# Layer 3 subtracts its row maxima on TensorE and takes its exponential from PSUM, like layer 1 does

## The chip, the cores and the metric

The kernel runs on one core of one Trainium2 chip. The metric is the device time of one execution in microseconds (us). The kernel before took 3059.12 us (median of 3 runs, 3057.17 to 3061.39). A core has the engines TensorE (PE in the profile, with its weight loads as PEld), VectorE (DVE), ScalarE (ACT), GpSimd (POOL) and SyncE (SP, which here only issues transfers). Each engine runs its own list of instructions in the order in which they were written and waits on semaphores for the others.

## The reference

Sixteen graphs of 512 nodes with 128 features pass through four attention layers. Before each one the features are normalized and clipped at zero. The last layer is the one that the change touches:

```python
Wh = jnp.einsum('bnf,of->bno', h, W)
f = Wh @ a1
g = Wh @ a2
e = jax.nn.leaky_relu(f[:, :, None] + g[:, None, :], negative_slope=0.2)
e = jnp.where(adj > 0, e, NEG_INF)
attention = jax.nn.softmax(e, axis=2)
h_prime = jnp.einsum('bij,bjo->bio', attention, Wh)
return jax.nn.elu(h_prime)
```

Layer 0 has four kinds of scores on one head, layer 1 has four heads whose scores need a relu over pairs of nodes for every hidden unit (by far the most work), layer 2 has eight heads.

## The kernel before, in words

Each of the 16 batches passes through three stages, "early" (layer 0 and the projections of layer 1), "middle" (the scores and attention of layer 1) and "late" (layers 2 and 3). The stages of three batches run side by side: while batch k is in its middle stage, batch k+1 is early and batch k-1 is late. So one "period" of the trace holds one of each stage.

Within a stage every engine has several chains of steps, written as generators: for example `adds`, `row_turn`, `late_scores` and `late_attends` on PE, `relus`, `take`, `row_exp`, `late_relus`, `late_exps` and `late_copies` on ACT, `relus`, `mirror`, `row_mask` and `late_max` on DVE. A table, `PLACES`, gives every step a place, and `merged` writes the steps of all chains in the order of place plus `PERIOD` times the stage's number. The table holds numbers, but they only set the order on each engine; the waits on semaphores set the time. `DVE_HEADS` says for each of the 104 first rounds of relus of layer 1 how many of the four heads DVE computes; ACT computes the others (lines 762 and 993).

Layer 1's middle stage goes by 16 groups of 32 nodes (q = 0 to 15). The rows that are left get shorter by 32 columns a group: 512, 480, 448, ... 32. For every group eight rounds of relus are written to a ring (`relu_s`, room for about six of the widest rounds), and `adds` on PE multiplies them into one of two banks; `take` on ACT empties a bank. `row_turn` on PE turns a group's scores and, with a small bfloat16 product (`max_rows`, `less_max`), subtracts the row maxima, so that `row_exp` on ACT (L790) takes the exponential straight from PSUM as it copies. The maxima for this are split on POOL into three bfloat16 parts (L672 to L676), turned by one product on PE, and copied by ACT (L782).

Layer 3 works on four tiles of 128 rows (n = 32 to 35 of the chains that layer 2 begins). For each: PE makes the scores (`late_scores`, `mask_l`, `parts_l`), ACT reads them with a relu into one of four slots of `ul` (L813), DVE adds the leaky part and finds the row's maximum (`late_max`, L890), ACT takes the exponential in place with the maximum as its bias (L825), PE turns the tile (L1160), ACT copies it to `pl_t` (L833) and PE multiplies it with the values (`attend`). DVE then divides (L1100, L1102), and `final` makes the output. All turns of layers 1, 2 and 3 share one PSUM bank, `turn_bank`, in the order of `TURN_FRONT`.

## Time and profile before

| | |
|---|---|
| median of 3 runs | 3059.12 us |
| the profiled execution: its time | 3059.67 us |
| the profiled execution: its span, first to last instruction | 3057.9 us |
| busy in the span: PE, DVE, ACT, POOL | 87%, 88%, 90%, 7% |
| mean granted clock of TensorE | 0.968 |

Busy time is the time in which at least one instruction of the engine was being executed, so instructions that overlap at their ends are not counted twice. The three large engines are nearly equal in it. What a saving on one of them is worth therefore has to be read from single stretches of a period, and from who waits for whom there. In the trace's rows a float32 product appears as two instructions, so "x16" there is "x8" in the program.

### The profile page before, as it was taken

The numbers are of one execution on the slowest core, as the hardware profiler recorded it, in microseconds if no ns is written. First come the engines' busy times: TensorE is split into PE (matmuls) and PEld (weight loads), VectorE is DVE, ScalarE is ACT, GpSimd is POOL, SyncE is SP. The second block draws the span as 40 slices with busy tenths as digits, with TensorE's granted clock in tenths as the row PEclk, the third lists the DMA queues.
The fourth block names the chain that finished last, engine by engine and source line by source line (L and its number), as shares of the span: only waits on it lengthen the run. The fifth ranks groups of instructions, "written<-read, shape, count | busy, mean of one in ns | idle before, by whom it ended". The sixth has DMA issues, their size and how long they took to land. (4 is left out here: it accounts for less than half of the span.)

```text
span 3057.9 us, 90955 instructions
## 1 busy us (share of the span) xinstructions
PE 2662.5 (87%) x34317; PEld 1385.6 (45%) x34317; DVE 2698.5 (88%) x8643; ACT 2766.0 (90%) x6194; POOL 218.0 (7%) x664
## 2 busy tenths in 40 slices
PE   4889898998989898998988989888898989988775
PEld 2353453535435353544535345353543536344343
DVE  4789989998999999999998999989999899997865
ACT  1889989999999999999898999989999899999955
POOL 1000000101000010000001000010000001000000
PEclk9999999999999999999999999999999999999987
DMA  1000000000000000000000000000000000000000
GB/s 38 1 27 1 19 13 19 13 2 20 12 19 13 15 16 2 19 13 19 13 13 9 11 19 13 19 13 1 20 12 19 13 15 17 2 2 13 1 13 4
DMA packets 30495, 39.59 MB, mean 13 GB/s; under 512 B 3048, under 2 KB 19824, under 8 KB 30064
## 3 DMA queue, kind: packets, MB, share of 16 engines
q1 hardware_dynamic: 30064, 33.78, 3.3%
q8 instruction: 279, 4.57, 0.6%
q14 instruction: 152, 1.25, 0.1%
HBM read 21.19 MB, written 4.19 MB: 8 GB/s over the span
## 5 line engine op out<-in xcount | busy, mean ns | idle before, releaser
L1134 PE MATMUL bank<-relu_s,slot_w 128*32 128x512 f32 (+3 forms) x16384 | 1106.1, 404 | 17.7 <-ACT relu_s L762 5.9
L762 ACT ACTIVATE relu_s<-y4b,y_biasb 128x512 f32<-128x512 f32 (+12 forms) x1640 | 814.7, 609 | 27.2 <-PE bank L1134 26.5
L762 ACT ACTIVATE relu_s<-y4a,y_biasa 128x512 f32<-128x512 f32 (+12 forms) x1640 | 812.3, 604 | 14.2 <-PE bank L1134 12.9
L1134 PEld LDWEIGHTS bank<-relu_s,slot_w 128*32 128x32 f32 x16384 | 429.9, 111 | 526.2 <-issue 250.0
L993 DVE TENSOR_SCALAR relu_s<-y4a,y_biasa 128x192 f32<-128x192 f32 (+12 forms) x1688 | 513.6, 373 | 23.2 <-PE bank L1134 12.5
L993 DVE TENSOR_SCALAR relu_s<-y4b,y_biasb 128x192 f32<-128x192 f32 (+12 forms) x1688 | 514.0, 373 | 7.6 <-PE bank L1134 7.6
L890 DVE CUSTOM_DVE_ANT_0 ul<-ul,bank 128x512 f32<-128x512 f32 x576 | 383.1, 679 | 79.4 <-ACT ul L813 75.0
L822 ACT ACTIVATE ul<-ul,nmaxl 128x512 f32<-128x512 f32 x512 | 386.0, 776 | 1.6 <-DVE nmaxl L890 1.5
L813 ACT ACTIVATE ul<-bank 128x512 f32<-128x512 f32 x576 | 347.4, 635 | 12.4 <-PE bank L1134 11.6
L1088 DVE SCALAR_TENSOR_TENSOR acc<-ul,rinvl,acc 128x512 f32<-128x512 f32 x448 | 332.3, 742 | 1.2
L1134 PE MATMUL bank<-h_te,h_ak 128*128 128x512 f32 x512 | 282.7, 637 | 47.8 <-DVE score L926 32.9
L1134 PE MATMUL bank<-parts_l,pick 128*128 128x512 bf16 x576 | 226.9, 394 | 74.6 <-DVE nmaxl L890 73.1
L1296 PE MATMUL bank<-ident,e 128*128 128x128 f32 x1024 | 206.9, 283 | 34.8 <-ACT p_t L790 31.2
L1134 PE MATMUL bank<-pick_c,parts_l 128*128 128x512 bf16 x576 | 226.1, 392 | 0.0
L1296 PEld LDWEIGHTS bank<-ident,e 128*128 128x128 f32 x1024 | 143.6, 140 | 125.8 <-issue 87.8
L790 ACT ACTIVATE p_t<-bank 128x512 f32<-128x512 f32 x256 | 157.1, 614 | 34.1 <-PE bank L1134 31.1
L1134 PE MATMUL bank<-max_rows,less_max 128*128 128x128 bf16 x1024 | 187.7, 219 | 0.0
L1134 PE MATMUL bank<-hw,pl_t 128*128 128x129 f32 (+1 forms) x1024 | 154.2, 296 | 35.0 <-ACT pl_t L833 31.2
L1020 DVE CUSTOM_DVE_ANT_0 e<-e,bank 128x512 f32<-128x512 f32 x256 | 173.7, 678 | 10.4 <-PE bank L1134 3.9
L1134 PEld LDWEIGHTS bank<-hw,pl_t 128*128 128x128 f32 x1024 | 135.9, 203 | 60.6 <-ACT pl_t L833 50.7
L926 DVE COPY_PREDICATED score<-is_kind,bank 128x512 f32<-128x512 uint8 x180 | 132.0, 733 | 31.8 <-issue 16.9
L1134 PEld LDWEIGHTS bank<-h_te,h_ak 128*128 128x128 f32 x512 | 80.8, 190 | 158.3 <-DVE score L926 60.0
(215 smaller groups left out, 3500.5 us busy)
## 6 DMA issues: line engine op xcount, KB each, us to landing
h_ak<-in_adj SPq DMA_DIRECT2D x16, 1024.0 KB, 5.4
x_in<-in_x SPq DMA_DIRECT2D x16, 256.0 KB, 2.8
mask_l<-mask_1a SPq DMA_DIRECT2D x8, 512.0 KB, 4.2
out<-x_out SPq DMA_DIRECT2D x16, 256.0 KB, 2.3
mask_l<-mask_1b SPq DMA_DIRECT2D x8, 512.0 KB, 3.3
wa_quad<-in_L_gnn_Wa SPq DMA_DIRECT2D x16, 0.1 KB
w_sb<-in_L_gnn_W SPq DMA_DIRECT2D x3, 64.0 KB
ak_row<-in_L_gnn_a SPq DMA_DIRECT2D x4, 0.5 KB
```

What stands on the lines that cost most here:

```text
L762: s.activation(relu_at(r, h), y4[odd][:, h, GROUP * q:NODES], ACT.Relu, bias=y_bias[odd][:, h, r:r + 1]).then_inc(relu_act, 1)
L790: s.activation(p1_t[:, q % PER_TILE, :, :].rearrange("p t i -> p (t i)"), turn_bank[:, :], ACT.Exp, scale=-1.0).then_inc(row_copied, 1)
L813: s.activation(ul[:, n % USLOTS, :], z_bank[n % 2][:, :], ACT.Relu, scale=lift(SLOPE2 if layer == 2 else SLOPE3)).then_inc(relul_ready, 1)
L822: ins = s.activation(u, u, ACT.Exp, scale=-1.0, bias=nmaxl[:, n:n + 1], accum_out=rsuml[:, n:n + 1])
L890: return v_.tensor_tensor_reduce(to, lifted, u, -slope, BIG, ALU.add, ALU.min, nmax)
L926: v_.copy_predicated(score, is_kind[:, n - 1, t, :], bank[:, :]).then_inc(free, 1)
L993: v_.tensor_scalar(relu_at(r, h), y4[odd][:, h, GROUP * q:NODES], y_bias[odd][:, h, r:r + 1], 0.0, ALU.add, ALU.max).then_inc(relu_dve, 1)
L1020: v_.tensor_tensor_reduce(e1[:, q, :], e1[:, q, :], mask_bank[:, :], -1.0, BIG, ALU.add, ALU.min, nmax1[:, q:q + 1]).then_inc(masked, 1)
L1088: v_.scalar_tensor_tensor(to, u, rinvl[:, n:n + 1], to, ALU.mult, ALU.add).then_inc(acc_ready, 1)
L1134: return T.matmul(o, l, r, start=start, stop=stop, skip_group_check=True)
L1296: T.transpose(turn_bank[:, tile(t)], e1[:, q, tile(t)], ident[:, :])
```

## The change

In layer 3 the exponential no longer runs in place before the turn. POOL splits the maxima of all four tiles at once (five small steps, `split_max`), PE turns them with one product (a new use "max3" of `turn_bank`), ACT copies them to `maxl_rows`, and each of the four turns of `ul` becomes four transposes and four small products (`turn_less`, the code of `row_turn`). ACT's four copies to `pl_t` become exponentials with the same operands; its four in-place exponentials are gone. Layer 2 stays as it was. DVE computes three heads fewer a batch and ACT three more (rounds 19, 49 and 85, whose rows are 448, 320 and 192 wide). The whole table `PLACES` has other numbers, so the order on every engine is another one.

```diff
-DVE_HEADS = (1, 2, 1, 2, 2, 2, 2, 1, 2, 2, 2, 2, 1, 2, 2, 1, 2, 2, 2, 3, 2, 3, 2, 2, 2, 2, 2, 2, 2, 2, 2, 1,
+DVE_HEADS = (1, 2, 1, 2, 2, 2, 2, 1, 2, 2, 2, 2, 1, 2, 2, 1, 2, 2, 2, 2, 2, 3, 2, 2, 2, 2, 2, 2, 2, 2, 2, 1,
...
-        "late_attends": (55.634, 62.904, 73.757, 86.317, 105.558, 111.086, 121.501, 121.502, 146.561, 157.204,
-            157.205, 157.903, 157.904, 159.018, 159.019, 163.128),
+        "late_attends": (63.931, 64.921, 82.271, 90.407, 112.63, 119.38, 123.908, 126.546, 157.984, 160.674,
+            164.043, 164.044, 165.381, 165.382, 169.469, 169.47, 172.464),
...
+                yield
+                pool.wait_ge(maxl_ready, k * ITEMS + ITEMS)
+                since(pool, turn_ready, TURN_USES.upto(k - 1, "max3"))
+                pool.sem_inc(pool_passed, 1)
+                split_max(nmaxl[:, ITEMS2:ITEMS], maxl_b[:, :], maxl_rest[:, :], maxl_split, 5 * k)
+
+            def split_max(of, to, rest, semaphore, count):
+                high, middle, low = [to[:, PER_TILE * part:PER_TILE * (part + 1)] for part in range(3)]
+
+                def own(n, ins):
+                    ins.then_inc(semaphore, 1)
+                    if n < 5:
+                        pool.wait_ge(semaphore, count + n)
+                        pool.sem_inc(pool_passed, 1)
+                own(1, g.tensor_copy(high, of))
+                own(2, g.tensor_tensor(rest, of, high, ALU.subtract))
+                own(3, g.tensor_copy(middle, rest))
+                own(4, g.tensor_tensor(rest, rest, middle, ALU.subtract))
+                own(5, g.tensor_copy(low, rest))
...
             def late_exps(k):
-                for n in range(ITEMS):
+                for n in range(ITEMS2):
                     yield
                     act.wait_ge(maxl_ready, k * ITEMS + n + 1)
                     u = ul[:, n % USLOTS, :]
-                    if n < ITEMS2:
-                        ins = s.activation(u, u, ACT.Exp, scale=-1.0, bias=nmaxl[:, n:n + 1],
-                                           accum_out=rsuml[:, n:n + 1])
-                    else:
-                        ins = s.activation(u, u, ACT.Exp, scale=-1.0, bias=nmaxl[:, n:n + 1])
-                    ins.then_inc(expl_ready, 1)
+                    s.activation(u, u, ACT.Exp, scale=-1.0, bias=nmaxl[:, n:n + 1],
+                                 accum_out=rsuml[:, n:n + 1]).then_inc(expl_ready, 1)
 
             def late_copies(k):
                 for layer in (2, 3):
+                    if layer == 3:
+                        yield
+                        act.wait_ge(turn_ready, TURN_USES.upto(k, "max3"))
+                        s.copy(maxl_rows[:, :], turn_bank[:, 0:P]).then_inc(turn_free, 1)
                     for t in range(TILES):
                         yield
                         act.wait_ge(turn_ready, TURN_USES.upto(k, f"pt{layer}.{t}"))
-                        s.copy(pl_t[:, :, :].rearrange("p t i -> p (t i)"), turn_bank[:, :]).then_inc(turn_free, 1)
+                        to = pl_t[:, :, :].rearrange("p t i -> p (t i)")
+                        if layer == 2:
+                            s.copy(to, turn_bank[:, :]).then_inc(turn_free, 1)
+                        else:
+                            s.activation(to, turn_bank[:, :], ACT.Exp, scale=-1.0).then_inc(turn_free, 1)
...
+            def turn_less(src, which, maxima):
+                for t in range(TILES):
+                    T.transpose(turn_bank[:, tile(t)], src[:, tile(t)], ident[:, :])
+                    ins = mm(turn_bank[:, tile(t)], less_max[:, which, :].broadcast_to([P, P]), maxima, False, True)
+                return ins
...
             def late_attends(k):
                 for layer in (2, 3):
                     for t in range(TILES):
-                        n = H2 * t + H2 - 1 if layer == 2 else ITEMS2 + t
+                        if layer == 3 and t == 0:
+                            yield
+                            pe.wait_ge(maxl_split, 5 * k + 5)
+                            bank_free(pe, TURN_FRONT, TURN_FREE, "late", "max3", k)
+                            mm(turn_bank[:, 0:P], maxl_b[:, :], ident_b[:, :]).then_inc(turn_ready, 1)
                         yield
                         if layer == 2:
-                            pe.wait_ge(acc_ready, k * ITEMS2 + n + 1)
+                            pe.wait_ge(acc_ready, k * ITEMS2 + H2 * (t + 1))
                         else:
-                            pe.wait_ge(expl_ready, k * ITEMS + n + 1)
+                            pe.wait_ge(turn_free, TURN_USES.upto(k, "max3"))
                         bank_free(pe, TURN_FRONT, TURN_FREE, "late", f"pt{layer}.{t}", k)
-                        turn(turn_bank, acc2[:, t % 2, :] if layer == 2 else ul[:, n % USLOTS, :]).then_inc(turn_ready, 1)
+                        if layer == 2:
+                            turn(turn_bank, acc2[:, t % 2, :]).then_inc(turn_ready, 1)
+                        else:
+                            turn_less(ul[:, (ITEMS2 + t) % USLOTS, :], t, maxl_rows[:, :]).then_inc(turn_ready, 1)
```

How the order moves is shown at three places of one batch in the middle of the program. The first is PE where layer 3's first tile is turned (`ul`). Before, the turn stands ahead of the last tile's scores (`mask_l`, `parts_l`), with the other tiles' turns among the adds (`relu_s,slot_w`):

```order
L1160 MATMUL bank<-ident,ul 128x128 x4
L1134 MATMUL bank<-y_rowa,p_t 32x33 x64
L1134 MATMUL bank<-relu_s,slot_w 32x128 x8
L1134 MATMUL bank<-mask_l,ident_b 128x512
L1134 MATMUL bank<-parts_l,pick 128x512
L1134 MATMUL bank<-pick_c,parts_l 128x512
L1134 MATMUL bank<-w_sb,h_te 128x128 x4
L1134 MATMUL bank<-hw,pl_t 128x129 x4
L1160 MATMUL bank<-ident,ul 128x128 x4
L1134 MATMUL bank<-relu_s,slot_w 32x128 x24
```

The same place after the change, from the last tile's scores to the first turn of `ul`:

```order
L1150 MATMUL bank<-pick_c,parts_l 128x512
L1150 MATMUL bank<-mask_1a,spread 128x512
L1150 MATMUL bank<-parts_1a,pick 128x512
L1150 MATMUL bank<-relu_s,slot_w 32x128 x32
L1150 MATMUL bank<-relu_s,slot_w 32x96 x32
L1150 MATMUL bank<-y_rowa,p_t 32x33 x64
L1150 MATMUL bank<-ident_b,maxl_b 128x128
L1150 MATMUL bank<-w_sb,h_te 128x128 x4
L1150 MATMUL bank<-mask_1a,spread 128x512
L1150 MATMUL bank<-parts_1a,pick 128x512
L1308 MATMUL bank<-ident,ul 128x128
L1150 MATMUL bank<-maxl_rows,less_max 128x128
```

All four tiles' scores now stand ahead of the first turn, and between the last score and the product that turns the maxima (`maxl_b`) stand 64 adds, one product with `mask_1` and `parts_1`, and one of layer 1's attentions (`y_rowa,p_t`).

The second place is ACT in the same stretch. Before, its four in-place exponentials (`ul<-ul,nmaxl`) stand between relus of the next batch (`y4b`):

```order
L825 ACTIVATE ul<-ul,nmaxl 128x512
L743 COPY sve<-bank 128x16
L762 ACTIVATE relu_s<-y4b,y_biasb 128x512 x3
L813 ACTIVATE ul<-bank 128x512
L747 COPY y_rowb<-bank 128x16x32
L813 ACTIVATE ul<-bank 128x512
L833 COPY pl_t<-bank 128x512
L762 ACTIVATE relu_s<-y4b,y_biasb 128x512 x2
L825 ACTIVATE ul<-ul,nmaxl 128x512
```

After:

```order
L825 ACTIVATE ul<-bank 128x512
L774 ACTIVATE relu_s<-y4b,y_biasb 128x512 x3
L784 COPY e<-bank 128x128
L774 ACTIVATE relu_s<-y4b,y_biasb 128x512 x5
L841 CAST maxl_rows<-bank 128x128
L786 ACTIVATE e<-bank,y_lifta 128x96
L759 COPY y_rowb<-bank 128x16x32
L849 ACTIVATE pl_t<-bank 128x512
L774 ACTIVATE relu_s<-y4b,y_biasb 128x512 x2
```

The exponentials in place are gone, the copy of the turned maxima (`maxl_rows`) is new, and eight relus of the next batch stand ahead of it where there were three ahead of the second last tile's relu.

The third place is PE at the end of the stretch, at the first adds of the next batch (`32x512`). After the change they follow the last turn of `ul` at once, and a layer 1 product, the last attention and a turn of layer 1 stand behind them; before, all of that stood ahead of them:

```order
L1150 MATMUL bank<-maxl_rows,less_max 128x128
L1150 MATMUL bank<-relu_s,slot_w 32x512 x8
L1150 MATMUL bank<-mask_1a,spread 128x512
L1150 MATMUL bank<-parts_1a,pick 128x512
L1150 MATMUL bank<-hw,pl_t 128x129 x4
L1308 MATMUL bank<-ident,e 128x128
L1150 MATMUL bank<-max_rows,less_max 128x128
```

From the first scores of layer 3 to those first adds PE has, in the program before, 6 turns of layer 1 (24 pairs of a transpose and a small product), 4 attentions of layer 3 and 5 products with `mask_1`; after the change it has 2 turns of layer 1, 3 attentions and 4 such products there, and in addition the 16 small products and the turn of the maxima. On ACT the same stretch loses 4 exponentials of layer 1, 3 relus and the output's exponential, which now stand behind it.

## Rows read from the trace of the kernel before

**Rows 1.** The page's busy times of each engine over the span.

```profile
PE 2662.5 (87%) x34317; PEld 1385.6 (45%) x34317; DVE 2698.5 (88%) x8643; ACT 2766.0 (90%) x6194; POOL 218.0 (7%) x664
```

**Rows 2.** The output's first step, first and last start, whole span and end.

```profile
L1112 DVE TENSOR_SCALAR x_out<-x_norml x16: 411/418/426, 403.5 to 3052.7; 128x512 f32<-128x512 f32 x16
...
L1112 DVE TENSOR_SCALAR x_out<-x_norml x2: 420/423/426, 2939.4 to 3052.7; 128x512 f32<-128x512 f32 x2
```

**Rows 3.** Busy us (and instructions) by stretch: PE, PEld, DVE, ACT, POOL; clock.

```profile
1314.00:1465.00 151.00, 135.25 (x1446) 62.80 (x1448) 141.72 (x440) 146.97 (x331) 9.65 (x27) 0.97 0.05 16
1465.00:1500.00 35.00, 34.17 (x746) 26.55 (x742) 31.18 (x111) 29.20 (x66) 3.43 (x13) 1.00 0.02 6
```

**Rows 4.** Who waited for whom from 1465 to 1500 us: ACT (total, times, longest).

```profile
ACT pl_t L833 <- PE bank L1160: 1.5, 2, 1.2
ACT max_rows L782 <- PE bank L1134: 1.5, 2, 0.8
ACT p_t L790 <- PE bank L1134: 1.3, 2, 1.1
```

**Rows 5.** Groups of ACT's instructions: busy time, mean of one, idle before.

```profile
L825 ACT ACTIVATE ul<-ul,nmaxl 128x512 f32<-128x512 f32 x64 | 45.8, 719 | 0.2 <-DVE nmaxl L890 0.2
...
L833 ACT COPY pl_t<-bank 128x512 f32<-128x512 f32 x128 | 78.8, 615 | 35.8 <-PE bank L1160 35.8
...
L790 ACT ACTIVATE p_t<-bank 128x512 f32<-128x512 f32 x256 | 157.1, 614 | 34.1 <-PE bank L1134 31.1
...
L782 ACT CAST max_rows<-bank 128x128 bf16<-128x128 f32 x64 | 17.7, 277 | 26.4 <-PE bank L1134 26.4
...
L762 ACT ACTIVATE relu_s<-y4a,y_biasa 128x448 f32<-128x448 f32 x112 | 65.9, 661 | 6.8 <-PE bank L1134 6.7
...
L762 ACT ACTIVATE relu_s<-y4a,y_biasa 128x320 f32<-128x320 f32 x136 | 67.1, 627 | 0.0
...
L762 ACT ACTIVATE relu_s<-y4a,y_biasa 128x192 f32<-128x192 f32 x104 | 39.1, 470 | 0.0
```

**Rows 6.** The same widths of relus on DVE.

```profile
L993 DVE TENSOR_SCALAR relu_s<-y4a,y_biasa 128x448 f32<-128x448 f32 x144 | 54.7, 444 | 0.7 <-PE bank L1134 0.7
...
L993 DVE TENSOR_SCALAR relu_s<-y4a,y_biasa 128x192 f32<-128x192 f32 x152 | 36.1, 311 | 0.0
```

**Rows 7.** PE in order of time: a turn with small products, later a plain one.

```profile
1471.78 0.27 PE L1296 MATMUL bank<-ident,e 128*128 128x128 f32 x1
...
1472.46 0.38 PE L1134 MATMUL bank<-mask_l,ident_b 128*128 128x512 bf16 x1
...
1490.67 0.60 PE L1160 MATMUL bank<-ident,ul 128*128 128x128 f32 x4
1491.11 0.38 PE L1134 MATMUL bank<-mask_1b,spread 128*128 128x512 bf16 x1
...
1492.94 0.22 PE L1134 MATMUL bank<-ident_b,max_b 128*128 128x128 bf16 x1
1493.09 0.66 PE L1134 MATMUL bank<-relu_s,slot_w 128*32 128x32 f32 x48
```

**Rows 8.** POOL in order of time: one split of four maxima (first and last step).

```profile
1485.86 0.19 POOL L672 CAST max_b<-nmax 128x4 bf16<-128x4 f32 x1 [2.21 <-DVE nmax L1020]
...
1487.33 0.19 POOL L676 CAST max_b<-max_rest 128x4 bf16<-128x4 f32 x1 [0.17 <-POOL max_rest L675]
```

**Rows 9.** ACT in order of time at the very end, last batch's layer 3.

```profile
3042.96 0.60 ACT L813 ACTIVATE ul<-bank 128x512 f32<-128x512 f32 x1 [0.67 <-PE bank L1134]
3043.45 0.58 ACT L833 COPY pl_t<-bank 128x512 f32<-128x512 f32 x1
```

**Rows 10.** ACT waiting for PE's adds behind the stretch (ring full).

```profile
1522.80 1.23 ACT L762 ACTIVATE relu_s<-y4a,y_biasa 128x448 f32<-128x448 f32 x2 [1.31 <-PE bank L1134]
```

**Rows 11.** PE in the stretch: cover for the chain of the maxima.

```profile
1478.90 1.30 PE L1134 MATMUL bank<-y_rowb,p_t 128*32 128x33 f32 x128
...
1483.62 2.84 PE L1134 MATMUL bank<-relu_s,slot_w 128*32 128x128 f32 x112
```

More of the change, by code:

```diff
@@ L173 @@
+        "final last": (145.863,),
     },
     "dve": {
[L175 to L181 removed]
@@ L257 @@
 TURN_USES = Uses([what for layer in (2, 3) for what in
-                  [f"turn{layer}", *(f"pt{layer}.{t}" for t in range(TILES))]])
+                  [f"turn{layer}", *(["max3"] if layer == 3 else []), *(f"pt{layer}.{t}" for t in range(TILES))]])
 VALUE_USES = Uses([what for layer in (2, 3) for what in
@@ L594, in _ @@
                 if part:
[L595 removed]
+                    pool.wait_ge(const_step, 12 + 6 * part)
                 one_where_zero(pick1[:, :, :], -H1 * part, [[-1, H1], [0, GROUP]]).then_inc(const_step, 1)
```

243 lines of the change are left out of this document (115 added, 128 removed), and 77 rows, old and new, of tables (DVE_HEADS, PLACES).

## The prediction

> **What bounds the kernel now.** I read the busy times of the engines first [rows 1]. They are nearly equal (2766 us for ACT, 2698 for DVE, 2662 for PE), so they name no bound. Next, the starts of the output's first step: 14 periods lie between the outputs of batch 0 and batch 14, (2939.4 - 403.5) / 14 = 181.1 us each [rows 2], and behind them a drain of 113 us in which only the last batch's late work runs. Then one period cut in two [rows 3]. From 1314 to 1465 us ACT is busy for 147.0 of 151 us and PE for 135.3: there ACT sets the pace. From 1465 to 1500 us, where layer 3's tiles and most turns of layer 1 stand, it is the other way round: PE is busy for 34.2 of 35 us, ACT for 29.2. The waits of that stretch say the same: of the 5.8 us in which ACT is idle there, 1.5 + 1.5 + 1.3 = 4.3 us are its three longest waits, all for PE [rows 4], while PE is idle for 0.8 us in all. So a period is an ACT-bound part and a PE-bound part, and the change touches both: it takes exponentials from ACT in the PE-bound part, gives PE more products there, and gives ACT relus in the ACT-bound part.
>
> **ACT's account, a batch.** Gone are four exponentials, 45.8 / 64 = 0.716 us each [rows 5]: -2.86. Three relus are added: 65.9 / 112 = 0.588, 67.1 / 136 = 0.493, 39.1 / 104 = 0.376 [rows 5]: +1.46. One 128x128 copy is added, like L782's, 17.7 / 64 = 0.28. The four exponentials from PSUM cost what the copies cost (157.1 / 256 = 0.614 against 78.8 / 128 = 0.616 [rows 5]): 0. Sum: -1.12 us. I use busy time per instruction rather than the mean of one, because instructions overlap at their ends, and ACT's busy time and waits together make up the period.
>
> **A rule against this saving.** The row gives 0.716 us for an exponential from SBUF to SBUF, ends counted once [rows 5]. The Trainium skill ("VectorE: DVE Perf Modes", the TRN2 errata) prices a ScalarE instruction from SBUF at 224 cycles plus its columns, (224 + 512) / 1.2 GHz = 0.613 us, an estimate from that page. By it the four would give 2.45 us and the net would be -0.71 a batch, 6 us less saved in all. The row is of this kernel with its neighbours running, so the sum goes by the row.
>
> **DVE's account.** Three relus less: 54.7 / 144 = 0.38 and 36.1 / 152 = 0.24 for the widest and the narrowest, about 0.3 between them: -0.9 us [rows 6]. I count this at nothing, since ACT and PE set the parts of the period; it helps if DVE is late for PE.
>
> **PE's account.** A turn with small products takes 1472.46 - 1471.78 = 0.68 us, a plain one 1491.11 - 1490.67 = 0.44 [rows 7]: four times 0.24 = +0.96. The turn of the maxima costs 1493.09 - 1492.94 = 0.15 [rows 7]. Sum: +1.11 us a batch, in the part where PE is the bound. If nothing else moved this would be paid in full. But the order moves more: ahead of the next batch's first adds PE loses four turns of layer 1 (2.7 us), one attention and one product with `mask_1`, so the stretch gets shorter by about 2 to 3 us, not longer. That work is not gone, it stands behind the first adds. Whether it is free there is the open question. For it: PE has 151 - 135.3 = 15.7 us of room in the ACT-bound part [rows 3]. Against it: the first 25 us behind the stretch are not such room, for ACT waited 1.31 us for PE's adds at 1522.8 [rows 10]. I take it as free, since only the first of the ACT-bound part is tight, and keep +1.11 as the bound from above.
>
> **POOL and the new chain.** The last tile's relu and maximum are followed by five steps on POOL, 1487.33 + 0.19 - 1485.86 = 1.66 us [rows 8], then the product and the copy. POOL is busy 7% of the span [rows 1], so its own time is hidden. PE waits at the turn of the maxima, and behind it are all its adds. What covers it: between the last score and that product PE has 64 adds, one product with `mask_1` and one attention. 56 such adds took 2.84 us and the attention 1.30 us [rows 11], so there are at least 4.1 us of cover, for a relu (0.60 [rows 9]), a maximum (about as long) and 1.66 us, some 3 us. It is covered by about 1 us if ACT and DVE come at once. I count it at 0; uncovered it costs at most the 1.66 us a batch.
>
> **The drain.** In the last batch nothing hides the chain. Before, the last tile's relu ran from 3042.96 to 3043.56 and the first copy of `pl_t` began ahead of its end, at 3043.45 [rows 9]. Now the first exponential needs that relu, a maximum (0.7, an estimate: like the relu it passes 512 columns), the split (1.66), the product and the copy (0.15 + 0.28, with hand-overs about 0.6), and the first turn with its products (0.68): 3043.56 + 3.64 = 3047.2, that is 3.75 us later. Each of the three other turns is 0.24 us longer: +0.72. Sum: +4.5 us.
>
> **The sum.** The exponentials of 15 batches lie beside other batches' work, those of the last in the drain; the relus are those of 16. ACT: 15 x (-1.12) + 1.46 = -15.3. With the drain, -15.3 + 4.5 = -10.8. The profiled execution took 3059.67 us, 0.55 above the median of the three runs: 3048.9 on its own footing, 3048.3 on the median's. I predict 3049.
>
> **The rivals.** (1) *PE's stretch stays the bound and the work put behind it is not free.* Then ACT's exponentials lay under PE's time anyway, and the period grows by PE's +1.11: 3059.7 + 15 x 1.11 + 4.5 = 3081. For it: ACT already waits 4.3 us or more for PE in this stretch [rows 4], and the wait at 1522.8 [rows 10]. Against it: ACT may use the freed time for relus of the next batch, and the new order has it further ahead (eight relus of it ahead of the copy of the maxima). It decides as soon as PE is busy without a gap from layer 3's scores to the third group's adds. If ACT's three relus are also paid in its own part, the time is 3081 + 16 x 1.46 = 3104; I keep that as unlikely, for then DVE's relief would be worth nothing either.
> (2) *The saving and the added work cancel.* ACT's freed time turns into more waiting for PE, the relus are covered by what DVE gives back, and only the drain is left: 3059.7 + 4.5 = 3064.2. For it: the same waits [rows 4].
> (3) *The chain of the maxima is not covered.* PE stands at the turn of the maxima for up to 1.66 us a batch: 3049 + 15 x 1.66 = 3074. It decides when ACT or DVE is over 1 us late for the last tile.
> (4) *POOL's added steps hold up DVE.* The first and the last step of a split took 0.19 us each while DVE worked [rows 8], so neither seems to have been held up. If DVE lost the time of five such steps, that is 5 x 0.19 = 0.95 us a batch, and at most 3049 + 15 = 3064. The Trainium skill ("SBUF — State Buffer", two separate sides) has such a rule: GpSimd and a DVE instruction with two SBUF inputs exclude each other for a whole instruction.
> (5) *The new order is simply better than the account.* If the three relus fall into waits that ACT has anyway, the full 2.86 us a batch is saved: 3059.7 - 15 x 2.86 + 4.5 = 3021. That is the lower bound.
>
> **How the numbers follow.** A measurement of this kernel tells 0.2% (6.1 us) from no change. My forecast together with (5) holds 0.50, nearly all faster; (1) 0.20, slower; (2) and (4) 0.20, mostly within 0.2%; (3) 0.10, slower. So faster 0.50, same 0.20, slower 0.30. The range goes from the bound of (5), 3021, to rival (1), 3081, and leaves the worse form of (1) and lucky orders out. For the faster case by itself I expect 3035 to 3053.
>
> **What would show it.** In the new profile: the outputs 180.3 us apart rather than 181.1; the group of 64 exponentials gone, ACT's busy time 15 to 20 us less and DVE's about 14 less; ACT's waits for PE in the layer 3 stretch not above 5.8 us of idle time; PE busy in that stretch still above 95% but the stretch shorter; hardly any wait of PE for POOL; the last 113 us about 4.5 longer. The forecast is wrong if PE waits for the split in most periods, or if ACT's waits for PE's adds behind the stretch grow from 1.3 us to 3 or more.

## The result, and the profile after

The changed kernel took 3075.1 us in the median of 8 runs (3066.7 to 3080.0), beside 3058.1 us for the kernel before (8 runs, 3051.9 to 3065.3): a ratio of 1.0044 with a 95% interval of 1.003 to 1.0059. Five more runs on another occasion gave 3071.6 (ratio 1.0047, 1.0035 to 1.0059). All 13 together have the median 3073.0, 14.3 above the 3058.7 of all runs of the kernel before. (The ratios here and below are estimates over all runs of a group and not quotients of its medians, which for the first eight is 1.0056.) The forecast of 3049 had the wrong sign: the change costs about 14 us. The measured time does lie inside the stated range of 3021 to 3081, near its slow end, but the forecast gave slower only 0.30 and faster 0.50. Two executions below, one of `heads_alone` (5278 us) and the profiled one of `no_small` (5821 us), took far longer than all others of their kernels and are in no median and no ratio.

The profiled execution (3066.7 us) is the fastest of the 13, which matters below. Its busy times answer to [rows 1], and the starts of the output's first step to [rows 2]:

```profile
PE 2653.9 (87%) x34291; PEld 1398.8 (46%) x34589; DVE 2676.5 (87%) x8595; ACT 2753.0 (90%) x6194; POOL 259.8 (8%) x745
```

```profile
L1128 DVE TENSOR_SCALAR x_out<-x_norml x16: 417/422/427, 412.0 to 3060.3; 128x512 f32<-128x512 f32 x16
...
L1128 DVE TENSOR_SCALAR x_out<-x_norml x2: 426/426/427, 2936.1 to 3060.3; 128x512 f32<-128x512 f32 x2
```

ACT is busy for 13 us less than before, and the outputs are (2936.1 - 412.0) / 14 = 180.3 us apart, the number forecast; in the second profiled execution of the same kernel (3075.0 us) they are (2943.6 - 410.7) / 14 = 180.9 us apart. In the first one the output of batch 14 thus did come earlier. The last output came later: 124.2 us lie between the last two outputs, where there were 113.3.

Since the place of the output's steps in the order moved too, I measure by a fixed point, the start of PE's last add of group 15. In the last batch it went from 2940.0 to 2931.3 (-8.7 us); from there to the last output it was 112.8 us and is 129.0 (+16.3). This stretch I call the drain. In the second profile it is 129.9 us, but the last add starts at 2938.8, only 1.2 us earlier than before. Cut at the last adds of batches 0, 14 and 15 and at the last output, the first profile differs from the kernel before by +2.1, -9.1, -1.7 and +16.3 us, the second by +1.2, +0.5, -2.9 and +17.1 (behind the output both have 0.5 less). So the drain's loss is in both profiles and the gain of 9.1 us in the periods in only one. The new order also has the adds earlier than other work of their batch, which makes the piece ahead of them shorter and the drain longer. From the last add of batch 14 to the last output it takes 280.9 us before and 295.5 and 295.2 after: +14.6 and +14.2, as much as the whole change costs.

The two stretches of one period that answer to [rows 3] (columns: stretch, length, busy us and instructions of PE, PEld, DVE, ACT and POOL, granted clock, DMA share, GB/s), 2 us later because the batch is:

```profile
1316.00:1467.00 151.00, 134.57 (x1480) 63.82 (x1496) 140.75 (x438) 147.67 (x332) 10.93 (x28) 0.98 0.05 16
1467.00:1502.00 35.00, 33.31 (x722) 25.53 (x723) 31.08 (x109) 28.61 (x65) 4.88 (x17) 1.00 0.01 4
```

Nothing has tipped over: the first is still ACT's and the second PE's. ACT's groups, to be read beside [rows 5] (busy us, mean ns of one, idle time before):

```profile
L774 ACT ACTIVATE relu_s<-y4a,y_biasa 128x448 f32<-128x448 f32 x120 | 70.4, 664 | 0.3 <-PE bank L1150 0.3
...
L849 ACT ACTIVATE pl_t<-bank 128x512 f32<-128x512 f32 x64 | 38.3, 598 | 63.1 <-PE bank L1150 62.3
...
L841 ACT CAST maxl_rows<-bank 128x128 bf16<-128x128 f32 x16 | 4.1, 258 | 7.8 <-PE bank L1150 7.8
```

Each item costs what the account said (0.598 us for an exponential from PSUM, 0.26 for the copy, and the 64 exponentials in place are gone). What is new stands in the last column: ACT is idle for 63.1 us ahead of the 64 exponentials, where it was idle for 35.8 us ahead of twice as many copies. (Of the 63.1 us 12.1 belong to the last batch alone, of the 35.8 it is 3.4.)

The end of the drain by stretch, first of the kernel before, then of the changed one:

```profile
3043.00:3058.00 15.00, 6.31 (x48) 5.16 (x46) 4.66 (x15) 5.15 (x9) 0.00 (x0) 0.88 0.06 18
```

```profile
3020.00:3031.00 11.00, 5.72 (x25) 4.94 (x24) 3.00 (x15) 0.60 (x1) 1.67 (x4) 0.50 0.01 1
3031.00:3039.00 8.00, 5.65 (x20) 2.18 (x19) 1.55 (x5) 2.96 (x5) 0.44 (x2) 0.59 0.00 0
3039.00:3065.00 26.00, 14.05 (x66) 11.30 (x65) 5.03 (x15) 3.88 (x7) 0.97 (x5) 0.54 0.03 10
```

The granted clock was 0.88 while the last tiles ran, and is 0.54, nearly all of it at 1.2 GHz. It was at half ahead of the last tiles in both kernels. Cut where it changed, first the kernel before, then the changed one:

```profile
3028.00:3040.90 12.90, 8.46 (x31) 5.44 (x32) 1.98 (x7) 2.70 (x5) 1.57 (x6) 0.50 0.01 1
3040.90:3054.50 13.60, 7.96 (x54) 5.89 (x54) 5.76 (x17) 6.58 (x12) 0.00 (x0) 1.00 0.00 0
```

```profile
3037.50:3040.90 3.40, 1.35 (x6) 0.23 (x4) 2.08 (x6) 1.19 (x2) 0.13 (x1) 1.00 0.00 0
3040.90:3064.00 23.10, 13.98 (x65) 11.30 (x65) 3.80 (x11) 3.28 (x6) 0.84 (x5) 0.50 0.03 11
```

Before, it came back for the last tiles; now it comes back at 3037.5 us and falls again at 3040.9, while PE stands still from 3039.1 to 3042.5. ACT's and PE's rows of that stretch (start, duration, what it waited for) show what that does:

```profile
3039.10 0.60 ACT L825 ACTIVATE ul<-bank 128x512 f32<-128x512 f32 x1 [0.44 <-PE bank L1150]
3042.82 0.27 ACT L841 CAST maxl_rows<-bank 128x128 bf16<-128x128 f32 x1 [3.12 <-PE bank L1150]
3044.78 0.60 ACT L849 ACTIVATE pl_t<-bank 128x512 f32<-128x512 f32 x1 [1.69 <-PE bank L1150]
3048.83 0.60 ACT L849 ACTIVATE pl_t<-bank 128x512 f32<-128x512 f32 x1 [3.46 <-PE bank L1150]
...
3056.93 0.60 ACT L849 ACTIVATE pl_t<-bank 128x512 f32<-128x512 f32 x1 [3.46 <-PE bank L1150]
```

```profile
3042.49 0.29 PE L1150 MATMUL bank<-ident_b,maxl_b 128*128 128x128 bf16 x1 [3.43 <-POOL maxl_b L679]
3045.43 2.09 PE L1150 MATMUL bank<-hw,pl_t 128*128 128x129 f32 x8 [0.69 <-ACT pl_t L849]
```

PE stands for 3.43 us for POOL's split. Then each tile passes through turn, exponential and attention one after the other, since all share one bank, and takes 3048.83 - 3044.78 = 4.05 us. Before it took 2.27, with this copy for the third tile and the next for the fourth:

```profile
3048.03 0.59 ACT L833 COPY pl_t<-bank 128x512 f32<-128x512 f32 x1 [1.69 <-PE bank L1160]
3050.31 0.58 ACT L833 COPY pl_t<-bank 128x512 f32<-128x512 f32 x1 [1.69 <-PE bank L1160]
```

### The profile page after: what moved, and what is told of

Same layout as the page of the kernel before. It is cut to its first block and busy times, and to the rows that moved or that the text cites. A ratio compares the mean times of both kernels' runs of the same rounds, so it can differ in the third digit from the quotient of the medians.

```text
span 3064.9 us, 91315 instructions
## 1 busy us (share of the span) xinstructions
PE 2653.9 (87%) x34291; PEld 1398.8 (46%) x34589; DVE 2676.5 (87%) x8595; ACT 2753.0 (90%) x6194; POOL 259.8 (8%) x745
## 5 line engine op out<-in xcount | busy, mean ns | idle before, releaser
L774 ACT ACTIVATE relu_s<-y4b,y_biasb 128x512 f32<-128x512 f32 (+12 forms) x1664 | 825.6, 614 | 17.2 <-PE bank L1150 17.2
L774 ACT ACTIVATE relu_s<-y4a,y_biasa 128x512 f32<-128x512 f32 (+12 forms) x1664 | 823.0, 609 | 17.0 <-PE bank L1150 17.0
L1150 PEld LDWEIGHTS bank<-relu_s,slot_w 128*32 128x32 f32 x16384 | 423.7, 110 | 517.5 <-issue 288.2
L1009 DVE TENSOR_SCALAR relu_s<-y4a,y_biasa 128x448 f32<-128x448 f32 (+12 forms) x1664 | 509.5, 374 | 35.6 <-PE bank L1150 21.5
L1009 DVE TENSOR_SCALAR relu_s<-y4b,y_biasb 128x448 f32<-128x448 f32 (+12 forms) x1664 | 510.0, 374 | 18.6 <-PE bank L1150 18.6
L1150 PE MATMUL bank<-parts_l,pick 128*128 128x512 bf16 x532 | 210.4, 395 | 74.8 <-DVE nmaxl L906 67.8
L1150 PE MATMUL bank<-pick_c,parts_l 128*128 128x512 bf16 x547 | 214.6, 392 | 4.8 <-ACT p_t L802 3.1
L1150 PEld LDWEIGHTS bank<-hw,pl_t 128*128 128x128 f32 x1024 | 135.6, 201 | 64.1 <-issue 35.7
L1150 PE MATMUL bank<-hw,pl_t 128*128 128x129 f32 (+1 forms) x1024 | 149.3, 291 | 17.1 <-DVE x_cb L1047 4.6
L1150 PEld LDWEIGHTS bank<-parts_l,pick 128*128 128x128 bf16 x576 | 56.4, 98 | 216.1 <-DVE nmaxl L906 186.7
```

Source lines behind the costliest of these rows:

```text
L774: s.activation(relu_at(r, h), y4[odd][:, h, GROUP * q:NODES], ACT.Relu, bias=y_bias[odd][:, h, r:r + 1]).then_inc(relu_act, 1)
L1009: v_.tensor_scalar(relu_at(r, h), y4[odd][:, h, GROUP * q:NODES], y_bias[odd][:, h, r:r + 1], 0.0, ALU.add, ALU.max).then_inc(relu_dve, 1)
L1150: return T.matmul(o, l, r, start=start, stop=stop, skip_group_check=True)
```

## The experiments

Twelve kernels were run, in three groups of four, each group beside its own runs of the kernel before (medians 3059.3, 3059.1 and 3057.6 us). Differences of a few us between kernels of two groups should be read with these medians beside them.

**1. The last batch by the old way** (`last_batch_old`). In batch 15 alone the old code runs:

```diff
+                if k == BATCH - 1:
+                    return
                 yield
                 pool.wait_ge(maxl_ready, k * ITEMS + ITEMS)
...
-                for n in range(ITEMS2):
+                for n in range(ITEMS if k == BATCH - 1 else ITEMS2):
...
-                        if layer == 2:
+                        if layer == 2 or k == BATCH - 1:
                             s.copy(to, turn_bank[:, :]).then_inc(turn_free, 1)
```

> The changed kernel, except that layer 3 of the last batch alone goes the old way: exponentials in place, plain turns, copies, no split of the maxima. The order tables are those of the changed kernel. Theory A (the steady part has gained about 7 us and the time is lost in the drain, 11 us of it in layer 3's last tiles, where PE stands still for the split): the stretch from layer 3's h_tl to the last x_out falls from 33.3 us to about 22, and the whole time by about 11 us against the changed kernel, to some 3064 in the median. Theory B (the loss comes from the re-planned order in all batches, and the drain's shape in the one profile is incidental): the time falls by less than 5 us.

Measured: 3063.8 us (11 runs), ratio 1.002 (1.0011 to 1.0029), 9.1 us under the changed kernel's 3073.0. From layer 3's `h_tl` to the output it took 23.6 us, and the granted clock was 1.00 from 3045 to 3058 us. Theory A holds: this piece of the loss is in the last tiles.

**2. PE kept busy in the drain** (`warm_drain`):

```diff
+                            if k == BATCH - 1:
+                                for _ in range(14):
+                                    mm(sums_bank[0][:, :], ident_b[:, :], mask_l[:, t, :])
                             pe.wait_ge(maxl_split, 5 * k + 5)
```

> The changed kernel with 14 products of 512 columns added on PE in the last batch only, written to a bank that nobody reads any more, at the place where PE stands and waits for POOL's split of the maxima. The output is unchanged. Theory A1 (the tiles of the drain take 4.05 us each because TensorE's granted clock has fallen to half while PE waited): with PE kept busy the tiles come about 2.5 us apart and the whole is 4 to 6 us faster than the changed kernel. Theory A2 (the tiles are slow because of the longer serial chain of turn, small products, exponential and attention, whatever the clock): the tiles stay near 4 us apart and the time is the same or up to 2 us longer.

Measured: 3067.6 us (12 runs), ratio 1.0026 (1.0016 to 1.0037), 5.4 us faster than the changed kernel by doing more. The two intervals of the ratios overlap at their ends, so that this rests on the trace as much as on the time. Its last stretch, then PE's rows and ACT's:

```profile
3046.00:3066.00 20.00, 11.18 (x81) 7.80 (x79) 5.19 (x15) 3.88 (x7) 0.96 (x5) 0.98 0.04 13
```

```profile
3046.22 3.19 PE L1150 MATMUL bank<-mask_l,ident_b 128*128 128x512 bf16 x14
3049.80 0.23 PE L1150 MATMUL bank<-ident_b,maxl_b 128*128 128x128 bf16 x1 [0.40 <-POOL maxl_b L679]
...
3052.04 1.16 PE L1150 MATMUL bank<-hw,pl_t 128*128 128x129 f32 x8 [0.69 <-ACT pl_t L849]
```

```profile
3046.42 0.60 ACT L825 ACTIVATE ul<-bank 128x512 f32<-128x512 f32 x1 [0.49 <-PE bank L1150]
...
3051.39 0.60 ACT L849 ACTIVATE pl_t<-bank 128x512 f32<-128x512 f32 x1 [1.05 <-PE bank L1150]
3053.91 0.60 ACT L849 ACTIVATE pl_t<-bank 128x512 f32<-128x512 f32 x1 [1.93 <-PE bank L1150]
```

With the 14 products in the gap the granted clock is 0.98 instead of 0.54, the attention takes 1.16 us instead of 2.09 and a tile 2.52 instead of 4.05. The clock made the tiles slow (A1), not the chain's length. The rest of the chain stays: from the last relu to the first exponential 4.97 us, where there were 0.49 to the first copy [rows 9].

The other profiles go with this, but not without exception. Where PE stood for less than 0.8 us ahead of the last tiles (the kernel before, `heads_alone`, `before_no_exps`, `best_mix`, `best_warm`), the clock was full and three tiles took 6.85 us each time. Where it stood for 3.43 us (both profiles of the changed kernel, `after_old_heads`), the clock was at half and they took 12.16. Where it stood for 2.55 us with the old code in the last batch, the clock stayed full once (`last_batch_old`, 6.80 us), fell at once (`no_chain`, 10.83) and fell midway (`old_code_new_order`, 9.51). So a pause of this length does not always bring the clock down, and kernels with it differ from run to run by up to 4 us for this reason alone.

**3. The old code in the new order** (`old_code_new_order`): the kernel before with the whole table and the heads of the changed one, here one line of it, and four places added for the exponentials (147.5, 148.7, 157.5, 160.0):

```diff
-        "late_attends": (55.634, 62.904, 73.757, 86.317, 105.558, 111.086, 121.501, 121.502, 146.561, 157.204,
-            157.205, 157.903, 157.904, 159.018, 159.019, 163.128),
+        "late_attends": (63.931, 64.921, 82.271, 90.407, 112.63, 119.38, 123.908, 126.546, 160.674, 164.043,
+            164.044, 165.381, 165.382, 169.469, 169.47, 172.464),
```

> The kernel before (exponentials in place, plain turns) with the order tables and relu heads of the changed kernel; the four exponentials that these tables don't have are placed right after the maxima. Theory A (the order is good in the steady part, ACT's saving of 2.9 us a batch comes from the exponentials that are gone, the drain costs 11 us through the split): periods near 181 plus 1 to 2, that is 182 to 183 us, with a drain as before, whole time 3060 to 3085. Theory B (the re-planned order is what costs): periods no shorter than the changed kernel's by more than 0.3 us, and the drain keeps the 3.5 us that layers 1 and 2 of the last batch take longer.

Measured: 3067.8 us (7 runs), ratio 1.0031 (1.0018 to 1.0043). The heads moved with the tables, so this mixes two things; experiment 6 takes them apart. In its profile the last add of group 15 starts at 2940.8 and the drain takes 121.4 us, 8.7 more than before. Of these, 3.2 us lie between that add and layer 3's `h_tl` (94.2 us, before 90.9), the others in the last tiles, where the clock fell. The 14 periods between the adds of batches 0 and 14 are 182.4 us long in the mean, where they were 182.2, and the outputs 180.9 us apart. Theory A's 1 to 2 us longer periods are not there. Both signs of theory B are: the periods are no shorter than the changed kernel's (181.6 and 182.3), and layers 1 and 2 of the last batch take longer. But the heads alone cost as much as this whole kernel loses (experiment 6), so it does not show that the order costs anything in sum.

**4. The changed kernel with the old heads** (`after_old_heads`), shown for round 19; rounds 49 and 85 likewise:

```diff
-DVE_HEADS = (1, 2, 1, 2, 2, 2, 2, 1, 2, 2, 2, 2, 1, 2, 2, 1, 2, 2, 2, 2, 2, 3, 2, 2, 2, 2, 2, 2, 2, 2, 2, 1,
+DVE_HEADS = (1, 2, 1, 2, 2, 2, 2, 1, 2, 2, 2, 2, 1, 2, 2, 1, 2, 2, 2, 3, 2, 3, 2, 2, 2, 2, 2, 2, 2, 2, 2, 1,
```

> The changed kernel with the relu heads of the kernel before: DVE computes the relus of rounds 19, 49 and 85 again, three a batch, and ACT three fewer. If ACT's busy time sets the period, the period shrinks by up to 1.46 us, to 179.1 us, and the whole by up to 20 us; if DVE and PE are as close to the bound as their busy times suggest, DVE's 0.9 us a batch comes back and the time stays within 5 us of the changed kernel. A change in the spread from run to run (3067 to 3080 us so far) would tie that spread to DVE.

Measured: 3065.6 us (12 runs), ratio 1.0017 (1.0007 to 1.0027): 7.4 us faster than the changed kernel. It lies between the two cases written down. The drain is as long as the changed kernel's (129.6 us), so the gain is ahead of it.

**5. The new code in the old order** (`change_old_order`). Only what would block is moved:

```diff
-        "late_attends": (55.634, 62.904, 73.757, 86.317, 105.558, 111.086, 121.501, 121.502, 146.561, 157.204,
-            157.205, 157.903, 157.904, 159.018, 159.019, 163.128),
+        "late_attends": (55.634, 62.904, 73.757, 86.317, 105.558, 111.086, 121.501, 121.502, 157.5755, 158.0, 158.6751,
+            158.6752, 159.0, 159.001, 160.5, 160.6, 163.128),
```

> The code of the changed kernel under the order tables and heads of the kernel before; only layer 3's turns, the copy of the maxima and one step of DVE are moved far enough back (by up to 11 places) that the new chain can run, and POOL's split gets a place. Theory A (the four exponentials taken from ACT lie under PE's time, and PE's 1.1 us of small products a batch are paid): no faster than the kernel before outside the drain, 0 to +17 us there, with a drain 8 to 11 us longer: 3067 to 3087. Theory B (ACT's saving is real and it is the re-planned order that ate it): the steady part is 15 us or more shorter than before, and the whole time under 3055.

Measured: 3173.3 us (5 runs), ratio 1.0379 (1.0365 to 1.0394). Both theories missed by far. The waits of its periods (from 400 to 2939 us: total, times, longest) say why:

```profile
ACT pl_t L845 <- PE bank L1146: 84.5, 55, 2.8
...
ACT maxl_rows L837 <- PE bank L1146: 30.1, 13, 2.4
PE bank L1146 <- POOL maxl_b L675: 23.7, 13, 2.2
```

PE waits for the split in each of the 13 batches of this window, 1.8 us a time, and ACT for what stands behind it. With an order that does not prepare for the chain, the change costs 7 us a batch, of which PE's wait for the split is 1.8; the others were not taken apart. The run says nothing on the exponentials; it shows what the re-planned order does for the new code.

**6. The new heads in the kernel before** (`heads_alone`), the edit of experiment 4 the other way round:

```diff
-DVE_HEADS = (1, 2, 1, 2, 2, 2, 2, 1, 2, 2, 2, 2, 1, 2, 2, 1, 2, 2, 2, 3, 2, 3, 2, 2, 2, 2, 2, 2, 2, 2, 2, 1,
+DVE_HEADS = (1, 2, 1, 2, 2, 2, 2, 1, 2, 2, 2, 2, 1, 2, 2, 1, 2, 2, 2, 2, 2, 3, 2, 2, 2, 2, 2, 2, 2, 2, 2, 1,
```

> The kernel before with the heads of the changed kernel: ACT computes three more relus a batch (rounds 19, 49 and 85), DVE three fewer; nothing else. The changed kernel was 9.5 us faster with the heads of before. If that holds for the other code and order too (ACT sets the pace where these relus stand): 5 to 23 us slower than the kernel before (1.46 us of ACT by 16 batches is the upper end). If the heads only matter in the order that was planned with them: within 3 us.

Measured: 3069.5 us (4 runs, without the one named above), ratio 1.0041 (1.0027 to 1.0056): 10.4 us slower. So three relus moved from DVE to ACT cost about 0.65 us a batch in this kernel and (experiment 4) about 0.5 in the changed one, less than half and a third of their 1.46 us on ACT. In its profile ACT is busy for 2788.5 us (before 2766.0), as added:

```profile
PE 2627.0 (86%) x34002; PEld 1382.8 (45%) x34317; DVE 2685.9 (88%) x8595; ACT 2788.5 (91%) x6242; POOL 223.2 (7%) x664
```

Where the rest went shows in ACT's waits for a free place in the ring (from 400 to 2939 us), first of the kernel before, then of this one:

```profile
ACT relu_s L762 <- PE bank L1134: 34.7, 30, 2.4
```

```profile
ACT relu_s L762 <- PE bank L1134: 24.5, 30, 2.5
```

About half of the 22.5 us that ACT was given were taken out of these waits, and about as much came out as time. The price a batch is a mean over 16: in this one profile, 2.9 us of the loss lie in batch 0, 3.4 in the last and 3.8 in the 14 between.

**7. The saving without its price** (`before_no_exps`):

```diff
-                for n in range(ITEMS):
+                for n in range(ITEMS if k == BATCH - 1 else ITEMS2):
...
+                        else:
+                            s.activation(to, turn_bank[:, :], ACT.Exp, scale=-1.0).then_inc(turn_free, 1)
```

> The kernel before, whose layer 3 leaves out the four exponentials in place in all batches but the last; its four copies become exponentials at the same cost, and the maxima are not subtracted (so the softmax of layer 3 is not the reference's). Nothing is added on PE or POOL, the order of all other steps stays. It is the saving of the change without its price. If ACT's 2.86 us a batch are on the path, the time falls by 15 x 2.86 = 43 us. If they lie under PE's time in that stretch, it falls by less than 10 us.

Measured: 3051.1 us (12 runs), ratio 0.9978 (0.9968 to 0.9988): 7.9 us gained out of 43. (A turn of these 15 batches also waits for the row's maximum instead of the exponential, so the chain of a tile got shorter too, and still no more was gained.) Its profiled execution is the fastest of the 12 (3041.8 us), so its periods are not compared here, only where its idle time stands. Its page and its groups of layer 3:

```profile
PE 2613.7 (86%) x34002; PEld 1380.5 (45%) x34317; DVE 2696.6 (89%) x8643; ACT 2733.8 (90%) x6134; POOL 224.0 (7%) x664
```

```profile
L835 ACT COPY pl_t<-bank 128x512 f32<-128x512 f32 x68 | 44.2, 650 | 8.4 <-PE bank L1164 8.4
...
L837 ACT ACTIVATE pl_t<-bank 128x512 f32<-128x512 f32 x60 | 35.9, 598 | 50.1 <-PE bank L1164 48.6
```

ACT worked for 32 us less, and its idle time ahead of `pl_t` grew from 35.8 us [rows 5] to 8.4 + 50.1 = 58.5. Of the freed time 22.7 us are spent in front of the very next step of the same tile, waiting for PE. This is the direct test of the failed step: in this stretch PE gives the pace.

**8. Three repairs together** (`best_mix`): the changed kernel with the old heads, the last batch by the old way, and the first and last stages in the old order:

```diff
-        "late_attends last": (62.893, 67.301, 72.347, 91.663, 91.664, 99.486, 99.487, 100.221, 124.139, 132.959,
-            132.96, 158.88, 158.881, 158.882, 163.438, 163.439, 163.44),
+        "late_attends last": (56.843, 66.024, 66.025, 77.282, 93.302, 101.989, 101.99, 103.071, 116.0, 134.859, 134.86,
+            134.861, 134.862, 138.89, 138.891, 138.892, 138.893),
...
+                if k == BATCH - 1:
+                    return
```

> The changed kernel's steady part (new layer 3, its order tables) with what the first four runs and the traces favour: the heads of the kernel before, the old layer 3 in the last batch alone, and the first and last stages ordered by the tables of the kernel before (the last ones moved back by 4 places). If the parts add up: 3075 - 9.5 (heads) - 11.3 (last tiles) - 1.3 (prologue) - 0 to 3.5 (layers 1 and 2 of the last batch) = 3050 to 3053, 6 to 9 us under the kernel before. If the gain of the heads was chance of the first runs: 3059 to 3062.

Measured: 3051.4 us (11 runs), ratio 0.998 (0.997 to 0.9989): faster than both kernels, as the sum of the parts said. The drain is 117.5 us, 4.7 more than before, nearly all of it ahead of layer 2's `h_tl`. The 1.3 us for the prologue did not come: PE's first add starts at 90.7 us, before 88.6, in the changed kernel's profiles 90.9 and 89.9. So the sum was met in part by chance.

**9. Without the small products** (`no_small`), built on experiment 1:

```diff
-                            turn_less(ul[:, (ITEMS2 + t) % USLOTS, :], t, maxl_rows[:, :]).then_inc(turn_ready, 1)
+                            turn(turn_bank, ul[:, (ITEMS2 + t) % USLOTS, :]).then_inc(turn_ready, 1)
```

> Like last_batch_old (the changed kernel whose last batch goes the old way, 3063.8 us), but the 15 other batches turn layer 3's tiles plainly: the 16 small products with the maxima are left out, so the maxima are not subtracted in layer 3. The split, its product and the copy stay. If PE is the bound in this stretch and its 4 x 0.24 us a batch are paid in full: 14 us faster, 3049 to 3050. If they are half covered: 5 to 8 us. If they lie in waits: within 3 us.

Measured: 3057.9 us (10 runs, without the one named above), ratio 0.9997 (0.9988 to 1.0006): 5.9 us faster than experiment 1, or 4.2 when each is taken against its own group's kernel before, of the 14 us that the products occupy PE. There is no profile of it to read.

**10. Without the chain of the maxima** (`no_chain`), built on experiment 1 too:

```diff
-                if k == BATCH - 1:
+                if k > 0:
                     return
...
-                            pe.wait_ge(maxl_split, 5 * k + (5 if k < BATCH - 1 else 0))
+                            pe.wait_ge(maxl_split, 5)
```

> Like last_batch_old, but POOL splits the maxima in the first batch alone and PE no longer waits for the split in the others; each turn waits only for its own tile's maximum. PE's products and ACT's copy stay as many, so the maxima subtracted are those of the first batch (the softmax is not the reference's). It takes away the wait for the chain and POOL's 15 us of work. If the chain is covered in the steady part, as the forecast took it: within 3 us of 3063.8. If PE stands for it, up to 1.66 us a batch: 10 to 25 us faster. If POOL's steps held up DVE, a few us of that remain.

Measured: 3065.9 us (7 runs), ratio 1.0023 (1.0012 to 1.0033), not faster than experiment 1 (3063.8). In the periods the chain is covered, and POOL's five steps cost nothing that shows. Its profiled execution had the clock at half in the last tiles and experiment 1's had not, so the 2 us between them say nothing. The trace of the changed kernel agrees. POOL's last step of one split, and PE's product, which comes 1.31 us after its end (0.5 to 1.95 us in the 15 batches ahead of the last, and PE waits in none of them):

```profile
1483.92 0.19 POOL L679 CAST maxl_b<-maxl_rest 128x4 bf16<-128x4 f32 x1 [0.17 <-POOL maxl_rest L678]
```

```profile
1485.42 0.23 PE L1150 MATMUL bank<-ident_b,maxl_b 128*128 128x128 bf16 x1
```

**11. More warming** (`best_warm`):

```diff
+                    if k == BATCH - 1:
+                        for _ in range(14):
+                            mm(sums_bank[0][:, :], ident_b[:, :], spread[:, :, :, :].rearrange("p a h g -> p (a h g)"))
                     pe.wait_ge(xn_ready[1], 2 * k + n + 1)
```

> The best kernel so far (best_mix, 3051.4 us) with 14 products of 512 columns on PE ahead of each of the two turns of the normalized features in the last batch, where PE stands idle for 4 to 5 us and its granted clock has fallen to half; they write to a bank that nobody reads. If the granted clock follows what PE did in the few us before, the following steps run at full clock and the time falls by 2 to 6 us, to 3045 to 3049. If the clock does not come back, or the products end later than what PE waits for: the same or up to 3 us slower.

Measured: 3048.5 us (9 runs), ratio 0.9972 (0.996 to 0.9983). That interval overlaps with best_mix's. Its one profile is of the slowest of the 9 executions (3056.0 us) and has a drain of 118.1 us, no shorter than 117.5. From 3020 to 3036 us the clock is 0.71 instead of 0.56, but from 2940 to 2960 it is 0.66 instead of 0.72. Inconclusive; what helped in experiment 2 was filling a gap directly ahead of PE's own long serial chain.

**12. The changed kernel again** (`after_again`), unchanged:

```diff
+# the changed kernel, once more
```

> The changed kernel as it is, once more, so that the experiments can be compared with it on the same chip and its spread from run to run can be seen (8 runs so far: 3066.7 to 3080.0 us). Expected: a median of 3070 to 3077, and a profile whose drain again takes 129 us from the last adds of group 15.

Measured: 3071.6 us (5 runs, 3069.0 to 3075.8), and a drain of 129.9 us, as expected. The clock of its last 26 us is 0.56.

## Why the prediction was wrong, step by step

**What bounds the kernel: right, and then not used.** The prediction said that the stretch with layer 3's tiles is PE's and the other ACT's. Both profiles and experiment 7 bear it out.

**ACT's account: the step that failed.** Its items are right within 0.03 us each, though ACT's busy time fell by 6 us less than they add up to. The error is in "I use busy time per instruction ..., because ACT's busy time and waits together make up the period": the four exponentials leave the stretch where ACT waits for PE, the three relus enter the stretch where ACT is busy for 147 of 151 us, and the two were added as if they were one currency. By the experiments 2.86 us less of the one kind is worth 7.9 / 15 = 0.53 us a batch, and 1.46 us more of the other kind costs 7.4 / 16 = 0.46 to 10.4 / 16 = 0.65. The forecast net of -15.3 us is thus about zero.

**DVE's account.** Counted at nothing, which the runs don't separate: heads_alone contains the relief of DVE and is slower all the same.

**PE's account: mis-sized.** +1.11 us a batch was set to 0 as "free behind the first adds". The small products cost 4 to 6 us in all, 0.3 to 0.4 of their 0.96 us a batch. The bound from above (rival 1) was far too high, the value taken too low. Nor did the work put behind the first adds hold ACT up: its waits for PE's adds went from 34.7 us (400 to 2939 us) to 31.7.

**POOL and the chain in the periods: right.** Covered by about 1 us it was said; 1.31 us in the trace, and taking it away gains nothing. Rivals 3 and 4 fall.

**The drain: mis-sized, +16.3 instead of +4.5.** It splits by the starts of its steps. The last relu starts 12.06 us after layer 3's `h_tl` (3030.9 before, 3027.0 after) in both. From it to the first `pl_t`: 0.49 before, 5.68 after, +5.2 where the prediction had +3.75. The three tiles: 6.85 before, 12.16 after, +5.3 where it had +0.72. To the output's first step: 2.42 and 3.36, +0.95. Sum +11.4. With PE kept busy (experiment 2) the same three are +4.5, +0.7 and 0, together +5.2, close to the forecast: the prediction priced the drain with rows at full clock, though it made PE stand still just ahead of it.

The other 4.8 us lie ahead of layer 3's `h_tl`, and the prediction has no term for them. Nearly all of it stands between the last add and layer 2's `h_tl`: 21.2 us in the kernel before, `heads_alone` and `before_no_exps`, which have the old order, 25.9 and 26.8 in the changed kernel's, 25.6 to 28.9 in all with the new one, `best_mix` with its old last tables among them (experiment 11, with products added there, has the 28.9). What stands there is seen on ACT from the last add on (2940.0 and 2931.3), first of the kernel before, then of the changed one:

```profile
2939.93 0.60 ACT L790 ACTIVATE p_t<-bank 128x512 f32<-128x512 f32 x1 [1.15 <-PE bank L1134]
...
2941.58 0.60 ACT L790 ACTIVATE p_t<-bank 128x512 f32<-128x512 f32 x1
```

```profile
2931.12 0.60 ACT L849 ACTIVATE pl_t<-bank 128x512 f32<-128x512 f32 x1 [1.44 <-PE bank L1150]
...
2933.64 0.60 ACT L849 ACTIVATE pl_t<-bank 128x512 f32<-128x512 f32 x1 [1.54 <-PE bank L1150]
2936.17 0.60 ACT L802 ACTIVATE p_t<-bank 128x512 f32<-128x512 f32 x1 [1.93 <-PE bank L1150]
```

Behind its last add PE has seven turns of layer 1 before, and after the change eight, and ahead of them a turn and two attentions of layer 3 of batch 14, the turns one after the other through the one bank. This is the work of which the prediction said that it "is not gone, it stands behind the first adds": in the last batch no adds run beside it. It is read from the traces; no run moved it back. A part of it is not lost but only changed places with the adds, which come 1.7 to 2.9 us sooner after batch 14's.

**The sum.** -7.9 (exponentials) + 7.4 to 10.4 (relus) + 4 to 6 (small products) + 14.4 (the end, from the last add of batch 14 on) + 1.2 to 2.2 (PE's first add starts later) = +19 to +25, against +14.3 measured (3073.0 - 3058.7). The other way from the old code in the new order: it is 8.5 us slower than before, and the heads (10.4), its end beyond that of `heads_alone` (2.0) and its first add (2.5) make 14.9. So 5 to 11 us are left over in the one sum and 6 in the other. They may be what the new order gains, or a sign that these prices don't simply add up; no run tells the two apart. Rival 2, "the saving and the added work cancel, only the drain is left", is nearest to what happened: with the end's true price it gives 3059.7 + 14.4 = 3074.1. That it comes so close is in part luck, since it has no term for the left-over.

**The signals.** Outputs 180.3 us apart came true in the one profile and misled (last section); they are 180.9 in the other. ACT's busy time fell by 13 us where 15 to 20 stood, DVE's by 22 where 14 stood. ACT's idle time in the layer 3 stretch was to stay under 5.8 us and is 35 - 28.61 = 6.4. The last 113 us became 124, not 117.5. Neither sign of being wrong came: PE waits for the split in the last batch alone, and behind the stretch of the trace shown ACT's waits for PE's adds are 0.36 + 0.90 us, where there was one of 1.31. Only ACT's idle time and the last output told of the failure.

## What to carry to other kernels

An instruction's duration is worth something only in the stretch where its engine gives the pace. If a change takes work out of one stretch and puts work into another, never net the two: price each where it stands, and count the saved one as a wait until the trace says otherwise. In a drain, ask what TensorE does in the microseconds ahead of its serial chain: the new chain with its wait of 3.4 us cost 5.2 us by itself and 6.2 more through the clock afterwards, and a few products nobody needs took those back. And when the order moves work behind something that hides it, look at the last batch, where nothing hides it.

## What the runs showed of the hardware that was not expected

**PE stands still where the profile shows nothing to wait for, and at places that come again.** In the changed kernel's profile 12 of the 14 periods between the adds of group 15 are 180.5 to 181.7 us long, 181.1 in the mean, 1.1 shorter than the 182.2 before. Two are 184.8 and 184.3 us; the second profile has three, of 185.1, 186.5 and 185.4, and there they eat the whole gain. Each of the five holds PE pauses ahead of which the profile shows no releaser ("issue"), two or more with 3.0 to 4.7 us in sum, where most other periods have one of about 1 us or none. The two of the first long period, the one inside a run of 128 short products:

```profile
1149.63 0.39 PE L1150 MATMUL bank<-y_rowb,p_t 128*32 128x33 f32 x23 [1.57 <-issue]
...
1305.21 0.83 PE L1150 MATMUL bank<-w_sb,h_te 128*128 128x128 f32 x6 [1.88 <-issue]
```

In the profiles of the changed kernel, last_batch_old, no_chain and best_mix the long periods that start at about 1130 and 2040 us, five batches apart, come again with such pauses 20 and 173 to 177 us behind their start. From 400 to 2900 us all such pauses sum up to 24.7 us in the kernel before, 28.1 and 35.7 in the two profiles of the changed kernel. The profile's third part lists a DMA queue for instructions:

```profile
q8 instruction: 281, 4.60, 0.6%
```

That PE there waits for its own instructions is a conjecture from this; no experiment changed the number of instructions to test it. What is shown is that a single profile can flatter a kernel by two or three such pauses: the period of 180.3 us that met the forecast is that of the fastest of 13 executions.
